# First norm's scale and shift for four sequences from one transfer of 4 KB rows; modulation quarters and loads reordered

### What is the reference?

```python
# first attention's conditional norm; emb is one row of 256 per sequence
scale, shift = jnp.split(emb @ W_emb + b_emb, 2, axis=-1)
xn = _rms_norm(x, g_norm) * (1.0 + scale) + shift
qkv = xn @ W_qkv
...
x = x + _L0_attn_ref(_L0_cond_ref(x, cond, ...), ...)
...
# third block: modulation from the same conditioning row
ada = (cond @ ada_w + ada_b)[:, None, :]
shift1, scale1, gate1, shift2, scale2, gate2 = jnp.split(ada, 6, axis=-1)
x1 = _ln(x) * (1.0 + scale1) + shift1
q, k, v = (x1 @ qkv_w + qkv_b)
...
```

### What was edited?

The two halves of the embedding weights are laid out as rows of 4 KB per partition and loaded by one transfer. TensorE multiplies them by the four conditioning columns themselves, both halves behind one wait, and VectorE reads the results with each column spread over its 32 tokens. VectorE's order becomes scale, inverse root, shift. In the load list `in_w_out2` and `in_ada1` now stand ahead of `in_rows`. Of the modulation, the first two quarters of load 1 are computed ahead of the second attention's output, in the place of quarter 0 of load 2; that quarter goes behind the last two quarters of load 1, and quarter 1 of load 2 goes behind the transposes.

```diff
-    "w_emb": (2, P, KD, D),
+    "w_emb": (P, 2, KD, D),
...
-        ss_ps, mod_ps = bank(0, cols=N), [bank(1, KD, N, cols=KD * N), bank(5, KD, N, cols=KD * N)]
+        ss_ps, mod_ps = bank(0, cols=N), [bank(1, KD, B, cols=KD * B), bank(5, KD, B, cols=KD * B)]
...
-            ("in_w_scale", w_emb[:, 0, :, :], a["w_emb"][0]),
-            ("in_w_shift", w_emb[:, 1, :, :], a["w_emb"][1]),
+            ("in_w_emb", w_emb[:, :, :, :], a["w_emb"]),
...
             ("in_ada0", ada_w[:, 0, :, :], a["ada_w"][0]),
+            ("in_w_out2", w_out2[:, :, :], a["w_out2"]),
+            ("in_ada1", ada_w[:, 1, :, :], a["ada_w"][1]),
             ("in_rows", rows[:, :], a["rows"]),
-            ("in_w_out2", w_out2[:, :, :], a["w_out2"]),
             ("in_pack3", pack3[:, :], a["pack3"]),
-            ("in_ada1", ada_w[:, 1, :, :], a["ada_w"][1]),
             ("in_ada2", ada_w[:, 2, :, :], a["ada_w"][2]),
...
-            pe.wait_ge(sem("cond_spread"), 1)
-            for c, name in enumerate(("in_w_scale", "in_w_shift")):
-                loaded(pe, name)
+            loaded(pe, "in_pack1")
+            loaded(pe, "in_w_emb")
+            for c in range(2):
                 for m in range(KD):
-                    last = accumulate(mod_ps[c][:, m, :], [(w_emb[:, c, k, m * P:(m + 1) * P], cond_rep[:, k, :]) for k in range(KD)])
+                    last = accumulate(mod_ps[c][:, m, :], [(w_emb[:, c, k, m * P:(m + 1) * P], cond[:, k, :]) for k in range(KD)])
                 last.then_inc(sem("mod1_made"), 1)
             keep_warm(2, 7)
...
             last.then_inc(sem("v_made2"), 1)
-            ada(2, 0, 1)
 
             pe.wait_ge(sem("x_biased"), KD)
             pe.wait_ge(sem("shifted2"), 1)
             for c in range(2):
                 mm(y2_ps[c], xT[:, c, :], ident[:, :], start=True, stop=False)
+            ada(1, 0, 2)
             head_out(2)
...
-            ada(2, 1, 2).then_inc(sem("mod_made_scale2"), 1)
-            ada(1, 0, 4).then_inc(sem("mod_made1"), 1)
+            ada(1, 2, 4).then_inc(sem("mod_made1"), 1)
+            ada(2, 0, 1)
...
             feature_major(1)
+            ada(2, 1, 2).then_inc(sem("mod_made_scale2"), 1)
             project_qk(0)
...
+            def spread(t):
+                return t.unsqueeze(2).broadcast_to([P, B, T])
+
+            def seqs(t):
+                return t.rearrange("p (b t) -> p b t", t=T)
+
+            dve.wait_ge(sem("vector_steps"), at["b_scale_made"])
+            dve.wait_ge(sem("mod1_made"), 1)
+            for k in range(KD):
+                mark(f"xn_scaled{k}", V.scalar_tensor_tensor(seqs(xn[:, k, :]), spread(mod_ps[0][:, k, :]), b_scale[:, k:k + 1], seqs(xT[:, k, :]),
+                                                             ALU.add, ALU.mult).then_inc(sem("vector_steps"), 1))
             dve.wait_ge(sem("rstd0_made"), 1)
             for k in range(KD):
-                mark(f"xn_rms{k}", V.scalar_tensor_tensor(xn[:, k, :], xT[:, k, :], g_norm[:, k:k + 1], rstd0[:, :], ALU.mult, ALU.mult
+                dve.wait_ge(sem("vector_steps"), at[f"xn_scaled{k}"])
+                mark(f"xn_rms{k}", V.scalar_tensor_tensor(xn[:, k, :], xn[:, k, :], g_norm[:, k:k + 1], rstd0[:, :], ALU.mult, ALU.mult
                                                           ).then_inc(sem("vector_steps"), 1))
-            dve.wait_ge(sem("mod1_made"), 1)
+            dve.wait_ge(sem("mod1_made"), 2)
             for k in range(KD):
                 dve.wait_ge(sem("vector_steps"), at[f"xn_rms{k}"])
-                mark(f"xn_scaled{k}", V.scalar_tensor_tensor(xn[:, k, :], mod_ps[0][:, k, :], b_scale[:, k:k + 1], xn[:, k, :], ALU.add, ALU.mult
-                                                             ).then_inc(sem("vector_steps"), 1))
-            dve.wait_ge(sem("mod1_made"), 2)
-            for k in range(KD):
-                dve.wait_ge(sem("vector_steps"), at[f"xn_scaled{k}"])
-                V.scalar_tensor_tensor(xn[:, k, :], mod_ps[1][:, k, :], b_emb[:, KD + k:KD + k + 1], xn[:, k, :], ALU.add, ALU.add
+                V.scalar_tensor_tensor(seqs(xn[:, k, :]), spread(mod_ps[1][:, k, :]), b_emb[:, KD + k:KD + k + 1], seqs(xn[:, k, :]), ALU.add, ALU.add
                                        ).then_inc(sem("xn_made"), 1)
```

More of the change, by code:

```diff
@@ L63 @@
     "pack1": (P, N1), "pack3": (P, N3), "rows": (P, NR), "b_v2": (1, D),
-    "w_emb": (2, P, KD, D), "w_k1": (P, KD, D), "w_qv1": (2, P, KD, D), "w1_fold": (P, KD, D), "w1_apply": (P, KD, D), "w_k2": (P, KD, D), "w_qv2": (P, 2, KD, D), "w_out2": (P, KD, D),
+    "w_emb": (P, 2, KD, D), "w_k1": (P, KD, D), "w_qv1": (2, P, KD, D), "w1_fold": (P, KD, D), "w1_apply": (P, KD, D), "w_k2": (P, KD, D), "w_qv2": (P, 2, KD, D), "w_out2": (P, KD, D),
     "ada_w": (NA, P, KD, ADA), "w_gate_up": (P, KD, 2 * F), "w_down": (P, KB, D),
@@ L435, in _ @@
             pe.wait_ge(sem("fold_kept"), KD)
+            pe.wait_ge(sem("cond_spread"), 1)
             ada(0, 0, 2).then_inc(sem("shift1_made"), 1)
@@ L1149, in layout @@
         "b_v2": b2[None, 2 * D:],
-        "w_emb": i["L0_cond_W_emb"].reshape(KD, P, 2, D).transpose(2, 1, 0, 3),
+        "w_emb": i["L0_cond_W_emb"].reshape(KD, P, 2, D).transpose(1, 2, 0, 3),
         "w_k1": w_qkv1[:, :, 1], "w_qv1": w_qkv1[:, :, 0::2].transpose(2, 0, 1, 3),
```

### Where does the old version spend its time?

One profiled execution on the slowest core, in us unless ns is written; L12 is line 12 of the kernel. 1 busy time (PEld: TensorE's weight loads), 2 busy tenths in 40 slices (PEclk: granted clock), 3 DMA queues, 4 the chain that ended last, 5 costly groups with the idle time before them and its releaser, 6 DMA issues.

```text
span 93.0 us, 2067 instructions; the slowest of 8 cores (90.4 to 93.0 us)
## 1 busy us (share of the span) xinstructions
PE 84.3 (91%) x814; PEld 64.6 (70%) x814; DVE 56.8 (61%) x157; ACT 33.2 (36%) x83; POOL 16.5 (18%) x43
## 2 busy tenths in 40 slices
PE   5968989889968899999999999999998999979980
PEld 1456868678857697796799489859856998434450
DVE  0592048613966722375386979977789905857961
ACT  5120468433520413369408231312035871305000
POOL 6586305832000060000000000000003800000000
PEclk9999999999999999999999999999999988888888
DMA  1969999999999999999898999930000000000002
GB/s 27 161 214 325 288 334 336 303 297 358 351 298 333 330 330 309 326 316 357 286 364 298 353 338 328 314 141 0 0 0 0 7 0 0 0 0 0 4 0 56
DMA packets 4043, 18.78 MB, mean 202 GB/s; under 512 B 577, under 2 KB 962, under 8 KB 2754
## 3 DMA queue, kind: packets, MB, share of 16 engines
q1 hardware_dynamic: 3890, 18.59, 63.4%
q10 hardware_dynamic: 144, 0.07, 0.2%
HBM read 18.52 MB, written 0.13 MB: 201 GB/s over the span
## 4 chain that ended last, share of the span: by engine, by line
PE 71%; DVE 12%; DMA 6%; ACT 4%; issue 3%; SPq 1%; DVEq 0%; ACTq 0%
PE ps L327 30%; PE ps L333 9%; PE ps L548 6%; DMA w_emb<-in_w_emb 6%; PE ps L614 4%; PE ps L596 4%; PE ps L537 3%; PE ps L502 2%; PE ps L527 2%; PE ps L417 2%; DVE pT L852 1%; ACT vblk L667 1%; PE ps L557 1%; PE ps L474 1%; PE ps L355 1%
## 5 line engine op out<-in xcount | busy, mean ns | idle before, releaser
L333 PE MATMUL ps<-warm 128*128 128x512 bf16 x48 | 14.4, 452 | 1.1 <-POOL warm L253 1.1
L327 PE MATMUL ps<-xmT,w_qkv_g 128*128 128x128 f32 x112 | 13.4, 277 | 0.0
L327 PEld LDWEIGHTS ps<-xmT,w_qkv_g 128*128 128x128 f32 x112 | 12.8, 192 | 0.0
L333 PEld LDWEIGHTS ps<-warm 128*128 128x128 bf16 x48 | 5.2, 111 | 7.2 <-issue 5.4
L734 ACT ACTIVATE kh<-ps,pack 128x128 f32<-128x128 f32 x16 | 4.6, 368 | 9.1 <-PE ps L327 7.1
L327 PE MATMUL ps<-w_qkv_g,xmT 128*128 128x512 f32 x16 | 7.6, 599 | 0.0
L316 POOL TENSOR_TENSOR xc<-mod,rows 128x256 f32<-128x256 f32 x1 | 1.4, 1430 | 33.2 <-DVE mod L874 33.2
L327 PE MATMUL ps<-ada_w,cond_rep 128*128 128x256 f32 (+1 forms) x28 | 6.2, 357 | 0.0
L548 PE MATMUL ps<-w_out,aT 128*128 128x256 f32 x24 | 5.9, 388 | 0.0
L930 DVE TENSOR_TENSOR qh<-ps,pack 128x512 f32<-128x512 f32 x4 | 2.8, 690 | 4.6 <-PE ps L327 4.6
L548 PEld LDWEIGHTS ps<-w_out,aT 128*128 128x128 f32 x24 | 4.4, 190 | 1.0 <-issue 0.5
(11 more groups left out here) (190 smaller groups left out, 155.2 us busy)
## 6 DMA issues: line engine op xcount, KB each, us to landing
w_qkv_g<-in_w_qkv SPq DMA_DIRECT2D x4, 1536.0 KB, 28.6
w_out<-in_w_out SPq DMA_DIRECT2D x2, 1024.0 KB, 34.9
w_ff<-in_w_ff SPq DMA_DIRECT2D x2, 1024.0 KB, 39.9
ada_w<-in_ada_w SPq DMA_DIRECT2D x3, 512.0 KB, 14.1
wgu<-in_w_gate_up SPq DMA_DIRECT2D x1, 1408.0 KB, 27.1
rows<-in_rows SPq DMA_DIRECT2D x1, 1152.0 KB, 13.1
wdn<-in_w_down SPq DMA_DIRECT2D x1, 768.0 KB, 33.0
w_emb<-in_w_emb SPq DMA_DIRECT2D x2, 256.0 KB, 4.4
```

Source lines behind the costliest of these rows:

```text
L327: last = mm(dst, w, m, start=(k == 0), stop=(k == len(pairs) - 1))
L333: mm(ps[:, b, :], warm[:, :], warm[:, :].unsqueeze(1).broadcast_to([P, 4, P]), start=True, stop=True)
```

### What were the times without the change?

| | us |
|---|---|
| time, median of 3 runs | 95.21 (94.72 to 95.25) |
| profiled execution's own time | 94.94 |
| its span on the profiled (slowest) core | 93.0 |
| TensorE busy | 84.3 (91%) |
| VectorE busy | 56.8 (61%) |
| chain: TensorE share | 71% |
| chain: VectorE share | 12% |
| chain: DMA share, all of it the transfer of `w_emb` | 6% |
| `w_emb`'s two transfers of 256 KB, issue to landing | 3.2 and 5.6 |

### Faster or slower?

Change in run time: +2.9%.

The changed kernel takes 97.84 us median of six runs (96.62 to 98.15), the kernel before 95.13 us beside it (94.70 to 95.63). The ratio is 1.0289, 95% interval 1.0241 to 1.0337: slower by 2.7 us, where 95.0 us was forecast. A later comparison (last two experiments) gave the same kernel 96.81 us against 94.76 us, ratio 1.0136 (1.0053 to 1.022); the change costs something each time, but not always the same. The profiled execution of the changed kernel, at 96.62 us, is the shortest of its six.

What follows compares the result with a forecast made beforehand. A transfer sets the order first, then a chain of waits through TensorE, VectorE and ScalarE runs to the end. The sum was 95.21 - 0.05 (earlier landing) - 0.15 (moved modulation) = 95.0 us, range 94.1 to 95.9.

Steps and rivals of the forecast that it cites:

- the landing of the joint transfer: Ahead of the key projection: both weight halves land at about 6.1 us, break-even 6.15 us, gain about 0.05 us.
- the strongest way to the other side: Ahead of the key projection: joint transfer lands at about 7.2 us, longer chain follows, 96.1 us; slower by over 1% 0.15.
- The chain behind the landing: From landing to key projection: weight loads, scale, root-mean-square and shift take about 2.85 us, 1.1 us more than before.
- 4 columns leave the pace to the weight loads: Scale and shift matmuls: four moving columns do not shorten the weight loads, 16 take about 1.95 us.
- The moved modulation: Later norm: one quarter fills the softmax's gap, another goes behind the transposes; projection starts about 0.15 us earlier.
- a shift at the key projection is passed on in full: From key projection to the end: waits chain through TensorE, VectorE and ScalarE without further transfer, passing any shift on fully.

Runs made afterwards that it cites:

- last two experiments: Changed kernel with 128 moving columns and six instead of two warming matmuls, 95.94 us; changed kernel unaltered, 96.81 us; kernel before beside them, 94.76 us.

### Why was the prediction wrong?

The forecast was 95.0 us, no change to speak of; the kernel became 2.7 us slower (97.84 against 95.13, ratio 1.0289). The largest single cause is a term that the forecast did not have: TensorE's granted clock fell to 0.50 (1.2 GHz) on all eight cores. The second is a term that it had and mis-sized: the landing of the joint transfer.

- **The clock was left out.** The forecast costed the scale and shift matmuls by their weight loads alone and treated the columns taken away as free. In the trace after, the granted clock falls to 0.50 between 7 and 16 us on every core, in two profiles of the kernel; before, it is 1.00 there on every core. Between key projection and output projection of the second attention, work that the change leaves alone but for two quarters of modulation in the place of one, that makes 20.69 instead of 19.43 us in the mean, 1.26 us of the 1.90 us by which the third block starts late. On the four cores whose clock averages 0.81 from 7 to 16 us that way takes 20.16 to 20.50 us, on the four at 0.62 it takes 20.95 to 21.16. With 128 columns and six instead of two warming matmuls in the changed kernel the clock held on all eight cores and the way was 19.41 to 19.44 us. With the four columns alone put into the kernel before, exactly the four cores whose clock fell took 20.39 to 20.53 us for that way, and the four whose clock held took 19.42.
- **What goes with the fall is little matmul work ahead of the key projection, from two sides.** The wait for the joint transfer leaves TensorE idle (0.7 to 1.6 us on seven cores), and then 16 matmuls of 4 instead of 128 columns follow. With 128 columns again, one core of eight fell; with ten instead of two wide matmuls ahead of the narrow ones, none; with 128 columns and six ahead, none; with the joint transfer and 128 columns in the kernel before, none. My first theory, that narrow matmuls suffice, failed on the run with ten. That the two act together is the reading that fits these counts; what exactly the clock answers to is not shown. The Trainium skill, page "TensorE: Matmul & The Clock Gate", section "HAM oscillation — how this bites in real kernels", puts such falls down to stretches in which TensorE idles. Here the trace agrees only in part: in the run with 128 columns the core that fell had the longest wait, 2.06 us, but core 0 of the changed kernel fell with no wait over 0.34 us ahead of it. Its timeline and its clock:

```profile
5.17 1.06 PE L332 MATMUL ps<-warm 128*128 128x512 bf16 x2
6.02 1.98 PE L326 MATMUL ps<-pack,w_emb 128*128 128x4 f32 x16
7.86 0.59 PE L332 MATMUL ps<-warm 128*128 128x512 bf16 x2
8.79 1.22 PE L354 MATMUL ps<-xn,w_qkv 128*128 128x128 f32 x8 [0.34 <-DVE xn L828]
```
```profile
8.00:9.00 1.00, 0.66 (x4) 0.24 (x3) 0.90 (x4) 0.00 (x0) 0.71 (x3) 1.00 1.04 308
9.00:10.00 1.00, 1.00 (x9) 0.75 (x8) 0.00 (x0) 0.27 (x1) 0.70 (x3) 0.85 0.95 291
10.00:11.00 1.00, 1.00 (x6) 0.88 (x5) 0.00 (x0) 0.29 (x2) 0.60 (x2) 0.50 0.98 295
```

- **The landing was mis-sized.** It was put at 6.1 us, just ahead of the 6.15 us at which the key projection would start as early as before. The 6.1 came from the 646 kB that core 0 of the kernel before had moved from 2.2 to 6.2 us, taken as if the first pack and both halves of the weights (668 kB) came in ahead of everything else. They do not: on that core the shift half landed only at 7.26 us, when the rates of its stretches add up to 1.04 MB, and in the changed kernel the joint transfer landed when 0.75 to 1.02 MB had been moved. By its 3.9 to 6.0 us from issue to landing it came at 5.1 to 7.2 us over the cores, 6.5 in the mean, and the 16 matmuls behind it start at 6.02 to 7.40 us, 6.72 in the mean. The profiled core, with its matmuls at 6.03, fits the forecast by luck; the last core starts them at 7.40. Core 0 was not a measure for all cores before the change either: cores 1, 2 and 6 did not wait for the shift half and started the key projection at 7.97 to 8.75 us, not 9.00. Rows of 4 KB did not bring the weights in early enough. The joint transfer alone, put into the kernel before, moved the key projection from 8.84 to 9.42 us in the mean, or to 9.21 without one core that ran its matmuls at nearly half pace. The forecast had named a landing at 7.2 us, worth 0.9 us, as the strongest way to the other side; on the latest cores it came true, and the clock came on top. With the clock held in the changed kernel the third block still started 0.71 us late in the mean (32.91 against 32.20), and 1.18 us of slowdown remained in the time (95.94 against 94.76).
- **The chain behind the landing was sized right where the clock holds.** The key projection was to start 2.85 us after the landing. With 128 columns and the wait filled it starts 2.79 to 2.89 us after the 16 matmuls begin, on all eight cores; with four columns and ten warming matmuls, 2.60 to 2.80. Where the clock fell while the 16 matmuls still ran (2.33 to 2.53 us on four cores of the changed kernel) it was 2.99 to 3.20 us, so a part of the late key projection is the clock's too. That 4 columns leave the pace to the weight loads was right: 16 narrow matmuls take 1.84 us on seven of the eight cores with ten warming matmuls ahead, 16 wide ones 2.02. The Trainium skill, same page, section "Back-to-back issue gap", has the spacing in such a stream set by weight load and matmul together; the trace agrees.
- **A part of that chain is VectorE's new order, and it was not questioned.** In the old order VectorE multiplies by the inverse root while TensorE still waits for weights or works on the first half; in the changed kernel it does so between scale and shift, behind the landing. With the joint transfer alone in the kernel before, in the old order, the key projection starts 2.51 to 2.56 us after the 16 matmuls begin on seven cores; the changed kernel with 128 columns and the wait filled needs 2.79 to 2.89. The new order costs about 0.26 us.
- **The moved modulation was right in size.** 0.15 us was forecast; from the output projection to the third block it is 3.76 instead of 3.93 us, 0.17 less, with the matmuls ahead of the transposes ending sooner and one quarter run in what was idle time. The gain is not safe: with ten warming matmuls far ahead of it, and nothing changed there, the same stretch took 3.90 to 3.95 us; why is open.
- **That a shift at the key projection is passed on in full was right,** and it is why both delays reach the end. From the third block's first projection to its end a core takes 58.9 to 59.0 us whether it starts at 31.42 us (the earliest before) or at 35.31 us (the latest after), and 60.6 to 60.8 us where the granted clock is 0.81 from about 75 us on.

That late fall also has a part in which core is the slowest. It hit cores 0 and 1 before, 2 and 3 after, and 4 and 5 with 128 columns and the wait filled, so the time hangs on how late those cores are. The slowest core of the kernel before started the third block at 32.34 us and ended at 93.0; with the early clock held it was 33.28 and 93.9, and that 0.9 is most of the 1.18 us left. In the changed kernel the latest core, at 35.31 us, was spared in the profile; with the late fall it would end at about 96.0 us, an estimate from 35.31 and 60.7. In three of the four executions at 97.8 us or more a slowest core, at 95.8 to 96.2 us, has a mean granted clock of 0.93 over the whole span, as core 2 of the profile has, which had both falls. In the fourth the slowest core's is 1.00, and why it was late stays open. The same change cost 2.7 us in one comparison and 2.05 us in the other by the medians.

### What carries over to other kernels?

A matmul made narrower need not be free, even when its weight load sets the pace: here its columns were part of the work that kept TensorE at full clock, and later matmuls that nobody changed paid the price, about one microsecond on each of four cores with the narrow columns alone. Before taking TensorE work out of an early stretch that also waits for a load, read the granted clock of every core there, and keep the columns or fill the wait. Where the slowest of eight cores is the time, take a landing from all eight cores, not from the profiled one, and do not read it off the bytes moved when later transfers are under way. And a step that used to run during a wait costs time once it stands behind it: here 0.26 of the 0.61 us that VectorE's pair takes.

### What did the runs show that was not expected?

The clock record did not show every slow stretch. With the joint transfer alone in the kernel before, one core ran its 16 matmuls in 3.67 us instead of 2.02 under a recorded clock of 1.00, and in the changed kernel with 128 columns two cores took 3.13 and 3.66 us. On these cores the two warming matmuls just before took 1.06 us instead of 0.59, so they had not yet reached full pace; durations told that, the clock row did not. The warming matmuls do not tell what follows, though: on five other cores of these two kernels they took 1.04 to 1.06 us too, and the 16 matmuls behind them ran in 1.98 to 2.02. In every kernel the first seven warming matmuls show it: about 3.2 us, some 0.45 us each, at a recorded 1.00, where two of them later take 0.59 us together.

The cores of one kernel differ more than expected at the very start: in the changed kernel's two profiles the scale and shift matmuls begin at 5.62 to 7.56 us for the same instructions and the same bytes.
